# Second graph attention: all thirty row tiles through a ring of ten buffers, none kept between groups

### What does this kernel compute?

```python
def rgat_conv(x, W, q, k, b, src, dst, etype, heads, out_ch, n_nodes):
    xr = jnp.einsum('nd,rdf->rnf', x, W)
    oi = xr[etype, dst]
    oj = xr[etype, src]
    alpha = jax.nn.leaky_relu(oi @ q + oj @ k, 0.2)
    m = jax.ops.segment_max(alpha, dst, num_segments=n_nodes)
    e = jnp.exp(alpha - m[dst])
    z = jax.ops.segment_sum(e, dst, num_segments=n_nodes)
    a = e / (z[dst] + 1e-16)
    msg = (a[:, :, None] * oj.reshape(-1, heads, out_ch)).reshape(-1, heads * out_ch)
    return jax.ops.segment_sum(msg, dst, num_segments=n_nodes) + b

h = jax.nn.elu(rgat_conv(x, W1, q1, k1, b1, src, dst, etype, 4, 192, 1250))
out = _layernorm(x + rgat_conv(h, W2, q2, k2, b2, src, dst, etype, 1, 768, 1250))
```

### What does the change do?

The list of kept tiles becomes empty. Nothing else in the source is edited; all that follows is derived from that list.

```diff
         NX2 = len(x2ring)
-        KEPT = [5, 12, 19, 26]
+        KEPT = []
         NRING = NX2 - len(KEPT)
```

### Where does the old version spend its time?

The page is one execution under the profiler, slowest core; times in us unless marked ns, Lnnn a source line. Parts: engine busy times, 40 slices in busy tenths (PEclk is TensorE's granted clock), DMA queues, the critical chain, the costliest instruction groups (busy, mean ns, idle before and its releaser), DMA issues.

```text
span 1432.3 us, 20253 instructions
## 1 busy us (share of the span) xinstructions
PE 1313.6 (92%) x7162; PEld 1181.4 (82%) x7162; DVE 1140.8 (80%) x1875; ACT 730.8 (51%) x1243; POOL 6.5 (0%) x19
## 2 busy tenths in 40 slices
PE   1899999999944799999999999999997999999995
PEld 1798655555632799999999999999987999999995
DVE  2776999999597899898998998686954666866874
ACT  1542332111000899799898995325734445465462
POOL 1000000000000000000000000000000000000000
PEclk9885999999975799999999999999998999999997
DMA  6440001211101433233333322694457776578561
GB/s 198 164 174 0 34 34 47 108 56 53 48 22 41 142 123 102 78 113 94 97 98 94 94 57 84 218 310 145 164 207 272 230 256 211 188 225 274 172 212 42
DMA packets 85084, 189.01 MB, mean 132 GB/s; under 512 B 7659, under 2 KB 59362, under 8 KB 84998
## 3 DMA queue, kind: packets, MB, share of 16 engines
q1 hardware_dynamic: 84806, 187.39, 39.4%
q0 software_dynamic: 192, 0.45, 0.1%
HBM read 148.21 MB, written 41.53 MB: 132 GB/s over the span
## 4 chain that ended last, share of the span: by engine, by line
PE 77%; DVE 13%; DMA 4%; ACT 3%; issue 2%; SPq 0%; DVEq 0%; ACTq 0%; POOL 0%; POOLq 0%
PE ps L1085 22%; PE ps L1030 21%; PE ps L882 14%; PE ps L911 8%; PE ps L928 4%; DVE arena L1218 4%; PE ps L867 2%; DVE arena L1278 2%; PE ps L858 2%; DVE arena L1282 1%; ACT arena L665 1%; DMA arena<-in_L_gnn_W 1%; ACT arena L666 1%; DVE ps L1348 1%; PE ps L845 1%
## 5 line engine op out<-in xcount | busy, mean ns | idle before, releaser
L1030 PE MATMUL ps<-arena 128*128 128x193 f32 x2400 | 398.7, 328 | 1.7 <-DVE arena L1282 1.5
L1030 PEld LDWEIGHTS ps<-arena 128*128 128x128 f32 x2400 | 394.1, 191 | 4.3 <-DVE arena L1282 3.5
L882 PE MATMUL ps<-arena,xT 128*128 128x384 f32 x720 | 243.8, 489 | 0.0
L665 ACT ACTIVATE arena<-arena,misc 128x640 f32<-128x640 f32 x240 | 196.9, 820 | 41.8 <-DVE arena L1278 23.5
L882 PEld LDWEIGHTS ps<-arena,xT 128*128 128x128 f32 x720 | 133.0, 191 | 79.8 <-issue 0.6
L666 ACT ACTIVATE arena<-arena,misc 128x640 f32<-128x640 f32 x240 | 195.5, 815 | 0.0
L1278 DVE TENSOR_TENSOR arena<-arena 128x1280 f32<-128x1280 f32 x120 | 178.3, 1486 | 19.6 <-ACT arena L666 17.1
L1282 DVE SCALAR_TENSOR_TENSOR arena<-arena,Ct 128x1280 f32<-128x1280 f32 x120 | 179.0, 1492 | 14.5 <-DVE arena L1278 9.9
L1085 PE MATMUL ps<-g_hi,x2a 128*128 128x416 f32 (+1 forms) x540 | 155.5, 357 | 11.0 <-DVE g_lo L1435 9.6
L1218 DVE SCALAR_TENSOR_TENSOR arena<-arena,misc 128x1250 f32<-128x1250 bf16 x108 | 156.6, 1514 | 0.0
L1085 PE MATMUL ps<-g_hi,x2b 128*128 128x416 f32 (+1 forms) x540 | 152.4, 352 | 0.0
(11 more groups left out here) (176 smaller groups left out, 1602.2 us busy)
## 6 DMA issues: line engine op xcount, KB each, us to landing
x2a<-xr_d SPq DMA_DIRECT2D x41, 768.0 KB, 4.6
x2b<-xr_d SPq DMA_DIRECT2D x41, 768.0 KB, 4.4
arena<-xr_d SPq DMA_DIRECT2D x120, 193.0 KB, 2.4
xr_d<-stg SPq DMA_DIRECT2D x60, 384.0 KB, 3.1
arena<-ab_d SPq DMA_DIRECT2D x12, 1280.0 KB, 6.4
arena<-in_L_gnn_W SPq DMA_DIRECT2D x6, 2304.0 KB, 9.1
xr_d<-arena SPq DMA_DIRECT2D x30, 386.0 KB, 2.7
arena<-in_L_gnn_W SPq DMA_DIRECT2D x6, 1152.0 KB, 6.3
```

The source lines that it names most:

```text
L665: nc.scalar.activation(e1[t % 5][:, h, :], abr[:, r, h, :], ACT.Exp, bias=qk1t[:, t, col + R * H:col + R * H + 1])
L882: last = mm(ps[2 + 2 * (t % 2) + b][:, 0:HF], xT[:, kt, t * P:(t + 1) * P], weights(WOFF[1] + r)[:, kt, b * HF:(b + 1) * HF], start=kt == ...
L1030: last = mm(bank1(g, i)[:, o:o + HD + 1], e1[t % 5][:, h, i * P:(i + 1) * P], xring[t % NX][:, o:o + HD + 1], start=False, stop=True, skip ...
```

### How long did it take before?

| | before |
|---|---|
| median of 3 runs | 1432.45 us (1432.42 to 1434.45) |
| the profiled execution: time, span | 1434.1 us, 1432.3 us |
| TensorE matmul, busy | 1313.6 us (92% of the span) |
| VectorE, busy | 1140.8 us (80%) |
| ScalarE, busy | 730.8 us (51%) |
| chain that ended last: TensorE, VectorE, DMA | 77%, 13%, 4% |
| largest line of that chain: L1085, matmuls of the second attention | 22% |
| loads of row tiles in the second attention (x2a and x2b) | 82, of 768 KB; 4.6 and 4.4 us to land |

### What was expected?

The prediction took TensorE to bound the second attention, with its start movable: 2.7 us from the earlier row store plus 0.5 us from a shorter store, 3.2 us off 1432.45, gave 1429.3 us, range 1427.6 to 1432.4 us.

### What happened to the run time?

The edit hardly moved the run time (-0.31%).

| | before | with the change |
|---|---|---|
| median | 1433.56 us (14 runs, 1430.88 to 1435.84) | 1429.40 us (14 runs, 1427.71 to 1431.06) |
| ratio to before | | 0.9969, 95% interval 0.9961 to 0.9978 |
| the profiled execution: time, span | 1434.1 us, 1432.3 us | 1430.6 us, 1428.8 us |
| loads of row tiles; read from HBM | 82; 148.21 MB | 90; 154.50 MB |

The change makes the kernel faster by 0.31% (0.22% to 0.39%), about 4.4 us (0.0031 x 1433.56). It reads 6.3 MB more, and nothing of the gain comes from that (the experiments show it).

What follows compares the result with a forecast made beforehand.

Steps and rivals of the forecast that it cites:

- Eight more loads cost nothing: Second attention, groups 1 and 2: eight added 768 KB loads, about 225 GB/s, nine steps to land, charged nothing.
- The start moves by 2.7 us: Before the second attention's first step: tile 5's load stops waiting, so the attention rows' store starts 2.7 us sooner.
- The store gets shorter by 0.5 us, at most 1.5: Store of the attention rows, 5.93 us: shrinks by 0.5 us, at most 1.5, without a tile load just ahead.
- The sum, 3.2 us and 1429.3 us: Whole kernel: earlier start and shorter store together take 3.2 us off 1432.45, giving 1429.3 us.
- The way to the other side: Group boundaries: bunched loads arrive late, TensorE stands one or two us a few times, about 1436 us; slower by over 0.2%: 0.06.

Runs made afterwards that it cites:

- the kernel that came out slower: Changed kernel with tile 4 and 5 loads behind the rows' reload, transposes and rows one unit earlier, steps 0 and 1 before unit 59's eviction: 1434.88 us, ratio 1.0018.

### Why was the prediction right?

**The main cause.** The kernel is 0.31% faster because the store of the attention rows no longer stands behind a tile load that waits. SyncE issues its transfers in program order. Before, tile 5 was kept in slot 6, whose release is the end of unit 57, and the row store came next but one in the program. With the list of kept tiles empty, tile 5 takes slot 5, whose wait is already met when SyncE reaches the load: it went out 0.66 us after the one ahead of it. Counted from the eviction of unit 56, the row store starts 2.75 us sooner and the first matmul of the second attention 3.97 us sooner: 2.75 us from the earlier start, and 1.21 us because the store and its reload together took less time. This was shown from both sides: with tile 6 kept instead of tile 5 and nothing else changed, the kernel took 0.9975 of the time before, with no load added (first matmul 16.02 us after that eviction, against 19.95 before and 15.98 with the change); with the change made and only tile 5's wait put back, it took 0.9995 (19.97 us).

**Eight more loads cost nothing: right.** The prediction charged nothing for four more tiles in each of groups 1 and 2, because the queue had moved 278 GB/s at a share of 0.86 and tiles had nine steps to land. With the wait put back the added streaming left the time at 0.9995 (0.9987 to 1.0004). With only six buffers for the thirty tiles the kernel took 1428.46 us; with half a tile of extra traffic per step on top of that (349 GB/s) it took 1429.03 us and no matmul waited; with a whole tile on top (404 to 415 GB/s) it took 1448.21 us. So there was far more room than the row with 278 GB/s showed.

**The start moves by 2.7 us: right.** The prediction read it as the distance between the row store and the end of ScalarE's copy of the rows, 1077.50 - 1074.8; counted from the eviction of unit 56, it measured 2.75 us.

**The store gets shorter by 0.5 us, at most 1.5: too small.** It went from 5.93 to 4.31 us, so 1.62 us, of which the reload gave back 0.41: 1.21 us in all. With both neighbouring tile loads moved behind the rows the store took 1.95 us, so 2.36 of the 4.31 us are owed to the two loads ahead of it. What the tile load and the unit's store that lay just ahead of the rows before each add to the 5.93 us isn't split. The Trainium skill's page "DMA: Bandwidth & Descriptors", in "Queues, rings and completion order" (the paragraph on HWDGE ordering), says that each DMA engine consumes the descriptors of a ring in order; the 4.31 and the 1.95 us agree with it. It doesn't explain all: with tile 5's load held one unit longer than before, and the same transfers just as close ahead, the store took 4.75 us, not 5.93.

**The sum, 3.2 us and 1429.3 us.** The first matmul came 3.97 us sooner, and the median is 1429.40 us. Nearly all of the 0.8 us between 3.2 and 3.97 is the store's term, 0.5 forecast and 1.21 measured. That the time itself was met to 0.1 us is luck: the forecast started from 1432.45 us (3 runs), 1.1 us below the median of 14 runs, 1433.56, and its gain of 3.2 us was 1.0 us below the 4.2 between the medians (4.4 by the ratio), so two errors cancelled. The forecast gain is 0.22%, the measured one 0.31% (0.22% to 0.39%), and the 3.97 us at the first matmul are 0.28%.

**What bounds it now.** The prediction capped the gain by the work of ScalarE and VectorE on the last units. That held: with the change ScalarE waits 0.3 us for the rows, and taking away the rest of the store's delay gave 0.46 us at the first matmul and no gain in the time that the intervals resolve (0.9973, against 0.9969 for the change). Drawing the first step's exponentials and mask ahead of the last unit's eviction gave 2.9 us more at the first matmul; TensorE's granted clock stayed at 1.00 there, where it was 0.50 at first in the others, which made the first 540 matmuls another 1.3 us shorter (102.59 against 103.92 us); the time was 1426.06 us, ratio 0.9942.

**The way to the other side didn't come.** The forecast's slower case was tiles that arrive late at a group boundary. The turns between groups cost 0.53 and 0.14 us in both kernels, and even a ring of six buffers for all thirty tiles kept the time, 1428.46 us.

### What carries over to other kernels?

Where one engine issues many transfers in program order, read what stands ahead of the transfer on the chain: a prefetch that waits holds back everything behind it, even if its own data is needed much later, and a prefetch that doesn't wait can still delay a small transfer behind it (2.4 us here for two tiles of 768 KB). A buffer map decides such waits: moving one tile by one slot was worth 4 us here, and the eight loads that the change seems to be about were worth nothing. Count such gains from an event just upstream, not from the start of the execution, and when one transfer is moved up, look for the one that it overtakes, as the kernel that came out slower showed.

### What did the runs show of the hardware?

- The time at half clock (0.50, which is 1.2 GHz) after TensorE's idle time isn't set by the length of that time. With the change (5.7 us of waiting) the granted clock was 0.50 until 1094, 3.1 us after the first matmul; before (9.6 us) until 1098, 5.5 us after it; with the wait put back in the changed kernel (9.7 us) it was 0.55 in the first window behind the one of the first matmul. The 540 matmuls of the first group took 103.97, 105.14 and 103.63 us, and 104.03 us after 11.9 us of waiting, in the run that waits one unit more. About 1 us of the 3.5 us between the two profiled spans (the 105.14 against the 103.97) is therefore not owed to the shorter wait. Windows before:

```profile
1094.00:1096.00 2.00, 2.00 (x7) 0.50 0.87 298
1096.00:1098.00 2.00, 2.00 (x7) 0.50 1.00 418
1098.00:1100.00 2.00, 2.00 (x11) 0.84 1.04 436
```

and after:

```profile
1092.00:1094.00 2.00, 2.00 (x7) 0.50 0.95 326
1094.00:1096.00 2.00, 2.00 (x11) 0.85 1.01 375
```

  The kernel with step 0 drawn into the last unit idled for 2.3 us and stayed at 1.00.
- The DMA engines moved 404 to 415 GB/s, mostly reads of HBM into SBUF, over 210 us of the run with twice the tile traffic. The Trainium skill's page "DMA: Bandwidth & Descriptors", in "Where 436 GB/s comes from", puts the ceiling of the fabric at 435 GB/s and about 358 GB/s as what binds transfers from HBM. The 404 to 415 GB/s lie below the first and above the second; they were held with one core at work, and no run here has more.
